# An expert loop of 24 tiles a pass, expert numbers four at a time, and three accumulators

**Profiler page.** How to read it: one execution, slowest core, us unless ns; L and a number is a source line. 1 busy time by engine, 2 the same in 40 slices (tenths; PEclk the granted TensorE clock), 3 DMA queues, 4 the chain that set the end, 5 groups by cost and what they waited for, 6 DMA issues and landing times. The chain is left out here.

```text
span 1783.8 us, 36815 instructions
## 1 busy us (share of the span) xinstructions
PE 1425.9 (80%) x10449; PEld 927.5 (52%) x10451; DVE 1112.1 (62%) x2613; ACT 775.9 (43%) x1562; POOL 847.5 (48%) x742
## 2 busy tenths in 40 slices
PE   3667572449999888998989168888899896999997
PEld 1333231427777666666666145555565563566564
DVE  3888985575565455565656367767666665454554
ACT  2656652324444344444444235454544442343443
POOL 2455462425556366666766327757567664000000
PEclk9878786569999999999999589989899997999999
DMA  6344543003223366666666510010000000000000
GB/s 209 125 134 143 166 127 126 1 17 111 104 104 110 114 115 122 115 122 117 119 113 119 150 55 1 2 48 1 2 1 2 1 1 1 1 24 12 12 24 24
DMA packets 94782, 129.19 MB, mean 72 GB/s; under 512 B 10480, under 2 KB 78320, under 8 KB 94320
## 3 DMA queue, kind: packets, MB, share of 16 engines
q1 hardware_dynamic: 67824, 90.29, 16.4%
q0 software_dynamic: 26880, 37.83, 12.0%
HBM read 55.23 MB, written 72.85 MB: 72 GB/s over the span
## 5 line engine op out<-in xcount | busy, mean ns | idle before, releaser
L1647 POOL TENSOR_TENSOR moe_lo<-moe_lo,moe_hi 128x512 f32<-128x512 f32 x192 | 249.2, 1314 | 170.8 <-ACT moe_lo L1842 169.2
L1323 POOL DMA_INDIRECT acc<-ex_y,ex_token x144 | 223.9, 1555 | 132.3 <-DVE ex_y L1403 72.3
L1842 ACT ACTIVATE moe_lo<-ps 128x512 f32<-128x512 f32 x192 | 114.5, 597 | 163.4 <-PE ps L1758 161.2
L1893 DVE TENSOR_REDUCE at_top<-ps 128x2 f32<-128x512 f32 (+1 forms) x204 | 130.5, 680 | 68.4 <-PE ps L1712 66.3
L1000 POOL DMA_INDIRECT slots<-sh_rows,sh_slot x128 | 124.3, 971 | 96.4 <-DVE sh_slot L1126 64.9
L1348 ACT ACTIVATE ex_sil<-ps 128x176 f32<-128x176 f32 x146 | 46.4, 318 | 211.1 <-PE ps L115 207.2
L1753 PE MATMUL ps<-at_q,moe_hi 128*128 128x512 f16 x384 | 117.7, 389 | 18.1 <-ACT moe_lo L1842 9.1
L113 PE MATMUL ps<-tm_xhi,l_hi 128*128 128x512 f16 x192 | 79.3, 413 | 65.9 <-POOL tm_xlo L299 65.9
L2084 POOL COPY ff_xc<-x 128x1024 f32 x9 | 10.3, 1140 | 219.1 <-PE ps L2097 209.9
L1390 DVE SCALAR_TENSOR_TENSOR ex_hid<-ex_sil,ex_weight,ps 128x176 f32<-128x176 f32 x146 | 58.0, 397 | 89.7 <-ACT ex_sil L1348 89.6
L113 PE MATMUL ps<-ff_xhi,l_hi 128*128 128x512 f16 x256 | 97.9, 382 | 2.4 <-DVE ff_xlo L2178 2.4
(11 more groups left out here) (301 smaller groups left out, 4426.8 us busy)
## 6 DMA issues: line engine op xcount, KB each, us to landing
ex_rows<-slots SPq DMA_DIRECT2D x150, 144.5 KB
slots<-x SPq DMA_DIRECT2D x72, 289.0 KB, 4.2
tm_wraw<-in_moe SPq DMA_DIRECT2D x64, 186.0 KB, 2.4
moe_lo<-acc SPq DMA_DIRECT2D x8, 1024.0 KB, 6.8
acc<-x SPq DMA_DIRECT2D x34, 128.0 KB, 3.6
x<-in_x SPq DMA_DIRECT2D x4, 1024.0 KB, 11.1
acc<-x SPq DMA_DIRECT2D x8, 512.0 KB, 4.9
out<-x SPq DMA_DIRECT2D x8, 512.0 KB, 2.9
```

Source lines behind the costliest of these rows:

```text
L1323: nc.gpsimd.indirect_dma_start(k.d_acc[s % ACCS], bass.IndirectOffsetOnAxis(token[:, s:s + 1], 0), y[:, s % YRING, :], None, compute_op=AL ...
L1647: nc.gpsimd.tensor_tensor(pr[:, v % RING_P, :], ex[:, v % RING_E, :], bias[:, g, t - kt, :, :].rearrange("p r n -> p (r n)"), ALU.mult)\
L1842: nc.scalar.activation(ex[:, v % RING_E, :], ps[:, 3 + v % 2, :], ACT.Exp, scale=SCALE)\
L1893: nc.vector.tensor_reduce(top[:, t, g, r0:r0 + heads], ps[:, 1 + u % 2, :].rearrange("p (r n) -> p r n", r=heads), AX_X, ALU.max).then_inc ...
```

**Old kernel.**

| what | us |
|---|---|
| median of 3 runs (1783.25 to 1784.38) | 1783.67 |
| the profiled execution | 1785.59 |
| its span | 1783.8 |
| TensorE busy | 1425.9 |
| VectorE busy | 1112.1 |
| ScalarE busy | 775.9 |
| GpSimd busy | 847.5 |
| additions of y (line 1323), 144, from the first to the last start | 624.7 to 991.1 |
| TensorE busy from 624 to 991 | 326.77 |
| TensorE busy from 991 to 1019.6 | 0.00 |

**Computes.**

```python
x = norm(x + timemix(x))                      # layer 0: recurrent time mixing
logits = h @ router_w.T                       # h: 4096 tokens x 256, 16 experts, top 4
comb = normalised top-4 probabilities
g = einsum('nh,ehi->eni', h, w_gate)          # expert width 176
u = einsum('nh,ehi->eni', h, w_up)
y = einsum('eni,eih->enh', silu(g) * u, w_down)
routed = einsum('enh,ne->nh', y, comb)
x = norm(x + routed + sigmoid(h @ sh_gate_w) * shared(h))
x = norm(x + attention(x))                    # layer 1: 16 heads, distance bias
x = norm(x + W2 @ fwht(silu(W1 x) * W3 x))
```

**Modification.** A pass of the expert loop has 24 tiles, so there are 6 passes. The numbers of the experts are loaded four at a time, at every fourth tile. There are three accumulators in HBM, and six places for y. The weights of layer 1, split by GpSimd within the loop, are loaded and split twice in a pass, in as many parts as before. The time-mix stage stores zeros into one accumulator more, and the attention stage loads and adds one more; to make room, its buffers begin at the start of the experts' weights.

```diff
-BODY = 12
+BODY = 24
-ACCS = 2
+ACCS = 3
...
-                        rows = k.d_acc[1][bass.ds(i * GTOK + P, GTOK)]
-                        sp.dma_start(rows.rearrange("(p r) h -> p (r h)", r=GROUP), zeros).then_inc(filled, 16)
+                        for c in range(1, ACCS):
+                            rows = k.d_acc[c][bass.ds(i * GTOK + P, GTOK)]
+                            sp.dma_start(rows.rearrange("(p r) h -> p (r h)", r=GROUP), zeros).then_inc(filled, 16)
...
-    RING, YRING = LOADS_AHEAD, 4
+    RING, YRING = LOADS_AHEAD, 2 * ACCS
+    PREPS, AHEAD = 2, 4
...
-                    if s == 0:
-                        prep.load(sp, i)
+                    if s % (BODY // PREPS) == 0:
+                        prep.load(sp, i * PREPS + s // (BODY // PREPS))
...
-                    experts += load_experts(n + 2, 1)
+                    if s % AHEAD == 0:
+                        experts += load_experts(n + 2, AHEAD)
...
-                    if s == BODY // 2:
-                        prep.split(pool, i)
+                    if s % (BODY // PREPS) == BODY // PREPS // 2:
+                        prep.split(pool, i * PREPS + s // (BODY // PREPS))
...
-        free = FF_BLOCKS * H
+        free = 0
...
-        settled, added = (there(1, F32, 2 * AU, H) for _ in range(2))
+        settled, *added = (there(c % 2, F32, 2 * AU, H) for c in (1, 1, 0))
...
-                for c, out in enumerate((settled, added)):
+                for c, out in enumerate((settled, *added)):
...
-                dve.wait_ge(pre_loaded, j * 32 + 32)
+                dve.wait_ge(pre_loaded, (j + 1) * 16 * ACCS)
                 mine = slice(half * AU, (half + 1) * AU)
-                nc.vector.tensor_tensor(settled[:, mine, :], settled[:, mine, :], added[:, mine, :], ALU.add)\
+                nc.vector.tensor_tensor(settled[:, mine, :], settled[:, mine, :], added[0][:, mine, :], ALU.add)\
+                    .then_inc(pre_vec.sem, 1)
+                wait(dve, pre_vec, j, f"part{half}")
+                nc.vector.tensor_tensor(settled[:, mine, :], settled[:, mine, :], added[1][:, mine, :], ALU.add)\
                     .then_inc(pre_vec.sem, 1)
```

More of the change, by code:

```diff
@@ L281, in _ @@
                                 .then_inc(filled, 16)
-                        rows = k.d_acc[1][bass.ds(i * GTOK + P, GTOK)]
-                        sp.dma_start(rows.rearrange("(p r) h -> p (r h)", r=GROUP), zeros).then_inc(filled, 16)
-            sp.wait_ge(filled, 16 * (LOADS_AHEAD + ACCS + GROUPS * (FILLS + 1)))
+                        for c in range(1, ACCS):
+                            rows = k.d_acc[c][bass.ds(i * GTOK + P, GTOK)]
+                            sp.dma_start(rows.rearrange("(p r) h -> p (r h)", r=GROUP), zeros).then_inc(filled, 16)
+            sp.wait_ge(filled, 16 * (LOADS_AHEAD + ACCS + GROUPS * (FILLS + ACCS - 1)))
         @block.gpsimd
@@ L1185, in expert_stage @@
     ITERS = SLOT_TILES // BODY
-    RING, YRING = LOADS_AHEAD, 4
-    assert BODY % RING == 0 and BODY % YRING == 0 and SLOT_TILES % BODY == 0
+    RING, YRING = LOADS_AHEAD, 2 * ACCS
+    PREPS, AHEAD = 2, 4
+    assert BODY % RING == 0 and BODY % YRING == 0 and SLOT_TILES % BODY == 0 and BODY % AHEAD == 0
     with ExitStack() as ctx:
@@ L1213, in expert_stage @@
                                     "h_hi", "h_lo", "down_done", "y_done", "masked", "weighed"))
-        prep = Layer1Split(nc, ctx, k, ITERS)
+        prep = Layer1Split(nc, ctx, k, PREPS * ITERS)
         block = ctx.enter_context(nc.Block())
@@ L1544, in attention_stage @@
         rstd = sb("rstd", [P, 2 * AU])
-        settled, added = (there(1, F32, 2 * AU, H) for _ in range(2))
+        settled, *added = (there(c % 2, F32, 2 * AU, H) for c in (1, 1, 0))
         pre_st, pre_mv = sb("pre_st", [P, 2 * AU, 6]), sb("pre_mv", [P, 2 * AU, 2])
         pre_std, pre_rstd, pre_shift = (sb("pre_" + n, [P, 2 * AU]) for n in ("std", "rstd", "shift"))
-        pre_vec = Steps(sem("settle_vector_steps"), ["sum0", "stats0", "sum1", "stats1", "mv", "rstd", "shift"])
+        pre_vec = Steps(sem("settle_vector_steps"), ["part0", "sum0", "stats0", "part1", "sum1", "stats1", "mv", "rstd", "shift"])
         pre_sca = Steps(sem("settle_scalar_steps"), ["std", "out"])
```

**Forecast.** TensorE was taken to set the expert loop's pace, with additions keeping up. From 1783.7 us, minus 12 (passes) and 15 (loads), plus 6 (attention's start) and 3 (later sums, zero stores), gave 1766 us, range 1746 to 1781.

**Outcome.** The edit cost 2.4% of the run time.

The kernel after the change takes 1827.68 us (1827.52 to 1828.94, 4 runs) against 1783.46 us before in the same runs: 1.0241 times as long, 95% interval 1.0229 to 1.0253. That is slower, by 44 us. The profiled execution has a span of 1825.8 us, 42.0 more than before.

The account below looks back on a forecast made before the run.

Parts of the forecast that it names:

- Four numbers a load: Expert loop: 108 tiles lose 0.2 us idle each, 22 us; 36 longer loads give back 7; net 15 us won.
- The pass ends: Expert loop: each pass costs 2.0 us extra at its end; twelve passes become six, 12 us won.
- The accumulators in the loop: Expert loop: two accumulators would hold back a faster TensorE; three with six y places let it through, earning nothing by themselves.
- The start of attention: Before TensorE's first attention work: loading another accumulator and two more sums of 1.23 us each cost 6 us.
- the third MB: Start of attention: loading the additional accumulator's data, beyond 2 MB loaded in 8.7 us, takes about 3.7 us more.
- The sums within attention: Attention: six later sums on VectorE, partly hidden; 3 us lost together with the hidden zero stores.
- the zero stores: Time-mix stage: eight more stores of zeros, hidden; 3 us lost together with the six later sums.
- The prediction's own way to a slower kernel: Four-number loads cost four single loads, only 12 us won; later sums, zero stores and start cost 17: 1789 us; slower 0.08.

**Why the prediction was wrong.**

The prediction said 1766 us and the kernel takes 1827.68 us. Of the 61.7 us between them, 43.8 lie in the loads of the experts' numbers (15 were to be won and 28.8 were lost) and 15.8 in attention with its sums (18.8 lost where 3 were forecast). So the main cause of the loss is twofold. Loading the experts' numbers four at a time stalls TensorE for 2.04 us at every fourth tile, and undoing that alone brought the kernel from 1827.68 to 1795.87 us. The third accumulator costs a third load and a second sum in a row at the start of attention, and within it second sums that keep TensorE waiting for VectorE; going back to two alone brought the kernel to 1798.67 us.

- **Four numbers a load: the step that failed.** The prediction took the idle 0.31 us ahead of each tile for the price of one load, let 108 tiles lose 0.2 us of it, and gave 7 us for the longer loads: 15 us won. It never looked at the load itself. A load of one number takes 307 ns on TensorE's sequencer and one of four 1202 ns in the changed kernel, so nothing is shared. One load a tile is mostly done while TensorE still works off queued matmuls, and shows as 0.3 us of idle; four in a row, with the range checks of each number behind them, outlast the queue and show as 2.04 us: in one case the load started at 736.0, the last queued matmul at 736.39, and the last range check only at 738.3. Measured with the numbers one at a time and all else as after the change, the expert loop took 354.1 us instead of 382.9: the step cost 28.8 us where 15 were to be won. The Trainium skill's page "Runtime: NRT & Kernel Launch" (section "Instruction fetch mechanics") prices register loads by the register, at about 200 ns each even in bulk. The trace agrees on a price by the register, but with 300 ns for these loads out of SBUF.
- **The pass ends: the size was right, not the way to it.** The prediction gave 12 us for six ends at 2.0 us. With three accumulators and the numbers one at a time the loop is 12.3 us under that before, and the gaps at its pass ends fell from eleven with 23.9 us in all to five with 10.9. No run has three accumulators at 12 tiles a pass, so their own share is not measured; in the kernel before VectorE waited only 4.5 us for additions to land. But with two accumulators the longer pass alone won nothing, 1783.24 us against 1784.07, since VectorE then waited 83.4 us for additions to land. And in the changed kernel an end became longer, because the load of four falls on it: at one of them 4.15 us of idle, after which the granted clock was 0.69 over 5 us and the next tile took 3.51 us instead of 2.05. All five ends were followed by such a tile, of 3.4 to 3.6 us.
- **The accumulators in the loop: right where TensorE got faster.** Two would hold a faster TensorE back, three let it through; with the numbers one at a time in both, this showed as 368.9 against 354.1 us for the loop, or 12.6 us by the medians without the two stretches of attention. With the numbers four at a time TensorE was slower, and there two accumulators did not hold the loop back: 377.7 us against 382.9 with three.
- **The start of attention: right.** 6 us were predicted for the third MB and the two further sums, and 5.9 were measured (28.5 to 34.4 us). The terms fit less closely: the third MB was put at 3.7 us, which no row gave, and the first sum came 2.9 us later behind the issue of the loads; the way from there to TensorE grew by 2.5 us, the two sums, and another 0.4 us passed ahead of the loads.
- **The sums within attention: mis-sized.** They and the zero stores were given 3 us together, as partly hidden work. The stores cost nothing, but attention, with the sums in it, took 18.8 us longer. Two in a row took 3.6 us where VectorE also owes TensorE the next row maximum, so TensorE waited 3.05 us instead of 0.85, and its granted clock over the sequence was 0.94 instead of 1.00. With the first sum of each pair moved to the end of the sequence before, attention was back at 469.1 us (468.5 before) with as many sums on VectorE, and the kernel took 1811.30 us instead of 1827.68. The sums are longer beside GpSimd's work, though no run takes that work away: a sum takes 1.23 us at the start of attention, while GpSimd waits, and the two of a pair 1.49 and 2.17 us within it, beside GpSimd's multiplications. The Trainium skill's page "SBUF — State Buffer" (section "Who interferes with whom") says that a tensor_tensor with both inputs in SBUF contends with GpSimd's reads; these rows agree.

The prediction's own way to a slower kernel had the right mechanism, four numbers as dear as four single loads, but had the loop lose nothing by it. That they could no longer be hidden behind queued matmuls was missing.

**What to carry to other kernels.**

Look up the duration of a register load in the trace before bundling several: here the price went by the number, so the bundle saved nothing and turned hidden time into a stall; one load per step, spread out, was the better form, by 28.8 us. Work that is added to an engine off the critical path has to be placed: find the stretch of its order where nobody waits for it, since here a second sum between two results that TensorE needs lengthened the sequence by 3.45 us, and with one of the two at the end of the sequence before it took 26.76 us, as with a single sum (26.74). When two limits lie close together, as TensorE and the chain of additions did here, taking away a part of one shows nothing until the other is moved too.

**What the runs showed of the hardware.**

In the changed kernel gaps of 2.0 to 2.2 us in TensorE's weight loads inside a pass left the granted clock at full speed, while the five gaps of 3.7 to 4.2 us at the pass ends were each followed by a stretch at half speed; at one of them, 4.15 us long, this cost another 1.5 us in the tile behind it. Other kernels show that no length of gap decides this by itself. With two accumulators and the numbers four at a time, two pass ends with gaps of 3.81 and 3.67 us were followed by a granted clock of 1.00; in the kernel before, three pass ends with gaps of 2.1 to 2.2 us were followed by 0.66, and the one with the longest gap, 2.35 us, by 1.00. No run tells what made the difference.

The end of a pass of the hardware loop, with the loads of three numbers that fall on it, leaves gaps of 2.0 to 2.5 us ahead of the next transposition, with 12 or 24 tiles in a pass. What stays open is why the loads were slower with three accumulators than with two: a median of 1202 ns against 1012 for four numbers, and of 336 against 306 for one. With 36 loads of four, 0.19 us each come to 6.8 us, an estimate that would cover the 5.2 us by which the loop with two was faster; no run shows that this is the cause.
